# Reordering the recurrent stage of a two-layer graph network with experts: rows transposed half a step ahead, old states in two banks

## The chip, the cores and the metric

The kernel runs on one core of one Trainium2 chip. The metric is the device time of one execution, in microseconds (us). The core's engines each work through a queue of their own in program order, and wait for each other on semaphores: TensorE (PE), VectorE (DVE), ScalarE (ACT), GpSimd (POOL), SyncE (SP, here only DMA issues).

## The reference

The input is 64 graphs of 128 nodes with 128 features. Four blocks follow, each added to its input, and each fed with a layer norm of it:

```
x = x + gat(layernorm(x), adj)        # attention over the edges, 8 heads
x = x + ffn16(layernorm(x))           # 16 experts, the best two of each row
x = x + gru(layernorm(x), adj)        # 3 layers, see below
x = x + ffn8(layernorm(x))            # 8 experts, the best two of each row

# gru: for each of 3 layers
m    = h @ weight[i];  aggr = A^T m                     # A = (adj != 0)
r, z = sigmoid(aggr @ wi_r + h @ wh_r + b), sigmoid(aggr @ wi_z + h @ wh_z + b)
n    = tanh(aggr @ wi_n + bi_n + r * (h @ wh_n + bh_n))
h    = (1 - z) * n + z * h
```

## The kernel before

The stages follow one another: attention, first mixture of experts, recurrence (the third block), second mixture, and a last sum. The change touches the recurrence alone. Graphs are taken in groups of four (512 columns), and groups in pairs: group b=0 and b=1 of a pair. There are eight pairs, and `recurrence_steps` makes steps u = -1 to 9. In step u four pairs are under way:

- `R` (pair u) goes through the three layers on PE, ACT and DVE;
- `N` (pair u+1) gets the results of the first mixture added (`combine_l0`, DVE) and its norm worked out (`normal_n` on DVE, `scale_n` on POOL, `normal_xn` on ACT);
- `C` (pair u-1) is done with its layers. Its states are turned back and added to the rows (`take_back`), normed once more (`normal_a`, `scale`, `normal_yg`) and put through the second mixture's gate (`transpose_yg`, `logits`, `choose_first`, `choose_second`, `ranks`, `pick_slots`);
- `L` (pair u-2) is sent: `send_all` on POOL scatters its rows to the experts' places in DRAM with eight indirect DMAs a group (L693). The copy `yg` that is sent has one buffer for each b, so `normal_yg` of a group of C waits until the group of L with the same b has landed.

A step has six **turns**, layer l = 0, 1, 2 by group b = 0, 1; I count them 1 to 6. The order of the code is the order on each engine; no scheduler changes it. On PE a turn is: the message products (L1063), two gate products of the state (L1069, L1072), the aggregation (L1077, after ACT has copied the messages, L1317), a third product of the state (L1082), and three products of the aggregate (L1085 to L1087, after ACT has copied it, L1322). ACT then makes two sigmoids (L1324, L1326) and a tanh (L1328), DVE the five element-wise operations between and behind them (L1817 to L1827). ACT runs the tanh of a turn before the message copy of the next one.

Turns 1 and 2 begin with `turnover`: PE transposes the old state of C (L1046) into the bank of group b, then the normed new rows of R (L1052) into the other bank. ACT copies the first to `back` for DVE's `take_back`, and the second to `hT`, on which the turn's first product waits.

Of the kernel before, what the change touches and what calls it, by code (L numbers as in the profile page):

```python
# [110 lines left out]
def two_layers(nc, x, adj, gat_w, gat_a1, gat_a2, gat_emb, gat_gamma, gat_beta, gate0_w, gate0_b, w1, w2, w3,  # L111
               gru_w, w_ih, w_hh, b_ih, b_hh, gate1_w, gate1_b, v1, c1, v2, c2, out):
    with ExitStack() as ctx:
# [141 lines left out]
        back = one(14)  # L255
# [45 lines left out]
        for k in range(2):  # L301
            tiles[k]["out"] = [sem(f"t{k}_out{j}") for j in range(4)]
        t_in = [sem(f"t_in{j}") for j in range(8)]
        r_combined, r_yTp, r_h0, r_adj, r_mp, r_m, r_aggp, r_agg, r_rz, r_np, r_sig, r_t, r_n, r_backp, r_backc = (
            sem(f"r_{n}") for n in ("combined", "yTp", "h0", "adj", "mp", "m", "aggp", "agg", "rz", "np", "sig", "t",
                                    "n", "backp", "backc"))
# [73 lines left out]

        def turn(G, l):

            return G.u * (2 * LAYERS) + (2 * l + G.b + 1)

# [179 lines left out]
        def _(pool):  # L564
# [185 lines left out]
            def recurrence(R, N, C, L):  # L750
# [17 lines left out]
                if L:  # L768
                    send_all(L[0], 1)
# [6 lines left out]
                if N:  # L776
                    scale_n(N[0])
                    scale_n(N[1])

# [5 lines left out]
        def _(pe):  # L785
# [254 lines left out]
            def turnover(R, C, L, b):  # L1040

                if C:
                    G = C[b]
                    pe.wait_ge(r_h[b], (G.u + 1) * LAYERS)
                    for q in range(Q):
                        ins = pe.transpose(heads[:, b, q * P:(q + 1) * P], hT[:, b, q * P:(q + 1) * P], ident[:, :])  # L1046
                    ins.then_inc(r_backp, 1)
                if R:
                    G = R[b]
                    pe.wait_ge(r_xn, G.g + 1)  # L1050
                    for q in range(Q):
                        ins = pe.transpose(heads[:, 1 - b, q * P:(q + 1) * P], xn[:, b, q, :], ident[:, :])  # L1052
                    ins.then_inc(r_yTp, 1)
                    pe.wait_ge(r_h0, G.g + 1)

            def layer(G, l):
                n = turn(G, l)
                first_one = isinstance(n, int) and n == 1
                bank, state = heads[:, G.b, :], hT[:, G.b, :]
                if l:  # L1060
                    pe.wait_ge(r_h[G.b], G.u * LAYERS + l)
                for q in range(Q):
                    ins = pe.matmul(bank[:, q * P:(q + 1) * P], state[:, q * P:(q + 1) * P], gru_w_sb[:, l, :],  # L1063
                                    start=True, stop=True)
# [14 lines left out]
                ins.then_inc(r_aggp, 1)  # L1079
                if not first_one:  # L1080
                    pe.wait_ge(r_t, n - 1)
                pe.matmul(small[:, :], gru_wT[:, 1, 2, :], state, start=True, stop=True)  # L1082

                pe.wait_ge(r_agg, n)
# [4 lines left out]
            def recurrence(R, N, C, L):  # L1089
                for l in range(LAYERS):  # L1090
                    for b in range(2):
                        if l == 0:
                            turnover(R, C, L, b)
                        if R:
                            layer(R[b], l)
                        if l == 0 and b == 1 and L:
                            ranks(L[1], 1)
                        if C and l == 1 and b == 0:
                            transpose_yg(C[0], 1)
                        if C and l == 1 and b == 1:  # L1100
                            logits(C[0], 1)
                        if C and l == 2 and b == 0:
                            transpose_yg(C[1], 1)
                        if C and l == 2 and b == 1:
                            logits(C[1], 1)
                            ranks(C[0], 1)
# [11 lines left out]
        def _(act):  # L1118
# [20 lines left out]
            def normal_yg(G, k):  # L1139
                act.wait_ge(*((f_shift, 2 * G.g + 2), (g1_shift, G.g + 1))[k])  # L1140
                if k == 0 and early(G, 1):
                    act.wait_ge(c_consts, LATE)
                if not early(G, 2):
                    act.wait_ge(sents[k][G.b], G.u * (2 * Q * 16))
                apart(act)
                for q in range(Q):
# [3 lines left out]
                ins.then_inc(gates[k]["y"], 1)  # L1150
# [168 lines left out]
            def layer(G, l):  # L1319
                n = turn(G, l)  # L1320
                act.wait_ge(r_aggp, n)
                act.copy(agg[:, G.b, :], heads[:, G.b, :]).then_inc(r_agg, 1)  # L1322
                act.wait_ge(r_rz, 2 * n - 1)
                act.activation(gate_r[:, G.b, :], ring[:, 0, :], ACT.Sigmoid, bias=bias_rz[:, 0:1]).then_inc(r_sig, 1)  # L1324
                act.wait_ge(r_rz, 2 * n)
                act.activation(gate_z[:, G.b, :], ring[:, 1, :], ACT.Sigmoid, bias=bias_rz[:, 1:2]).then_inc(r_sig, 1)  # L1326
                act.wait_ge(r_t, n)
                act.activation(cand[:, G.b, :], cand[:, G.b, :], ACT.Tanh, bias=gru_b[:, 0, 2:3]).then_inc(r_n, 1)  # L1328

            def normal_xn(G):  # L1330
                act.wait_ge(n_shift, G.g + 1)
                apart(act)
                for q in range(Q):
                    ins = act.activation(xn[:, G.b, q, :], features(G)(q), ACT.Identity, scale=rstd[:, q:q + 1],
                                         bias=shift[:, q:q + 1])
                ins.then_inc(r_xn, 1)

            def recurrence(R, N, C, L):
                for l in range(LAYERS):
                    for b in range(2):  # L1340
                        if C and l == 0:
                            act.wait_ge(r_backp, C[b].g + 1)
                            if not early(C[b], 1):
                                act.wait_ge(r_back, C[b].g)
                            act.copy(back[:, :], heads[:, b, :]).then_inc(r_backc, 1)
                        if R and l == 0:
                            G = R[b]
                            act.wait_ge(r_yTp, G.g + 1)
                            act.copy(hT[:, b, :], heads[:, 1 - b, :]).then_inc(r_h0, 1)
                            act.copy(by_graph(adj32[:, b, :]), graphs(edges, G.g)).then_inc(r_adj, 1)  # L1350
                        if R:
                            messages(R[b], l)

                        if l == 0 and b == 0:
                            if R:
                                normal_xn(R[1])
                            if L:
                                gap_exp(L[0], 1)
                        if l == 1 and b == 0:
                            if L:  # L1360
                                gap_exp(L[1], 1)
                            if C:
                                normal_yg(C[0], 1)
                        if C and l == 1 and b == 1:
                            copy_ygT(C[0], 1)
                        if C and l == 2 and b == 0:
                            normal_yg(C[1], 1)
                        if l == 2 and b == 1:
                            if N:
                                normal_xn(N[0])  # L1370
                            if C:
                                copy_ygT(C[1], 1)
                        if R:
                            layer(R[b], l)
# [23 lines left out]
        def _(dve):  # L1398
# [382 lines left out]
            def combine(G, layer):  # L1781

                ch = Chain(dve, r_chain, 1, G.g + layer * NG)
                dve.wait_ge(got_in[G.b], 16 * G.u + (layer * (NG // 2) + 1) * 16)
                x_of = features(G)
                for k in range(2):
# [7 lines left out]
            def combine_l0(G):  # L1794
                combine(G, 0).then_inc(r_combined, 1)
# [11 lines left out]
            def take_back(G):  # L1807

                dve.wait_ge(r_backc, G.g + 1)
                dve.tensor_tensor(graphs(xs, G.g), graphs(xs, G.g), by_graph(back[:, :]), ALU.add).then_inc(r_back, 1)  # L1810

            def layer(G, l):
# [10 lines left out]
                ch.step(dve.tensor_tensor(state, state, z, ALU.mult))  # L1823
# [11 lines left out]
            def recurrence(R, N, C, L):  # L1835
                for l in range(LAYERS):
                    for b in range(2):
# [8 lines left out]
                        if L and l == 0 and b == 0:  # L1846
                            choose_second(L[1], 1, gate1(L[1], CHOOSE1))
# [4 lines left out]
                        if N and l == 1 and b == 0:  # L1852
                            combine_l0(N[0])
                            normal_n(N[0])
                        if l == 1 and b == 1:
# [67 lines left out]
```

## Time and profile before

| | us |
|---|---|
| median of three runs (lowest to highest) | 1584.77 (1582.98 to 1585.9) |
| the profiled execution, and its span | 1584.86, 1583.1 |
| recurrence, first state product to the end of the last turn | 741.19 to 1171.45 |
| from there to the first product of the second mixture | 70.7 |

Over the span PE is busy for 82%, DVE 63%, ACT 50%, POOL 47%. A busy PE is not an idle-free one: the ends of its products are modelled, so waits are better read from the start of one product to the start of the next.

### The profile page before, as it was taken

What the parts mean: (1) busy time and instruction counts of PE and PEld (TensorE: products, weight loads), DVE (VectorE), ACT (ScalarE), POOL (GpSimd) and SP (SyncE); (2) the same over time, 40 slices, a digit from 0 to 9 for tenths busy, and PEclk for the clock granted to TensorE, in tenths of its full rate; (3) what the DMA queues carried; (4) which work ended last, traced back from release to release, by engine and by line L of the source; (5) the groups of instructions that cost most, each with busy time, mean ns of one, the idle gap of its engine ahead of it and who ended that gap; (6) DMA issues with size and microseconds to landing.
All of it is one profiled execution on the core that took longest, in us unless ns stands there. A gap on an engine that the chain in (4) does not pass through costs nothing.

```text
span 1583.1 us, 38746 instructions
## 1 busy us (share of the span) xinstructions
PE 1301.4 (82%) x9448; PEld 1030.7 (65%) x9479; DVE 992.4 (63%) x3339; ACT 790.9 (50%) x1869; POOL 743.1 (47%) x914
## 2 busy tenths in 40 slices
PE   4999999999978989993998898888851699999930
PEld 1777776777767879992555555455531599999920
DVE  3477878778766757672667777676755244444445
ACT  2666666666654334442555555555531355555510
POOL 3126565666656666661013445335345445555420
PEclk9999999999988999996999999999985799999965
DMA  5401111111012233325000111010001122222246
GB/s 145 157 14 49 35 47 34 47 34 32 21 47 66 84 103 97 93 78 169 27 14 28 44 38 52 29 40 27 16 25 41 56 68 66 67 66 67 66 132 206
DMA packets 117583, 100.02 MB, mean 63 GB/s; under 512 B 16736, under 2 KB 106368, under 8 KB 117504
## 3 DMA queue, kind: packets, MB, share of 16 engines
q1 hardware_dynamic: 86288, 49.20, 11.3%
q0 software_dynamic: 17568, 37.31, 7.1%
q10 hardware_dynamic: 13648, 12.58, 2.5%
q8 instruction: 34, 0.56, 0.1%
q14 instruction: 45, 0.37, 0.1%
HBM read 55.95 MB, written 43.09 MB: 63 GB/s over the span
## 4 chain that ended last, share of the span: by engine, by line
PE 45%; DVE 17%; POOL 13%; issue 11%; ACT 6%; DMA 5%; DVEq 1%; SPq 1%; ACTq 0%; another core or an unknown queue 0%; POOLq 0%
PE ring L1020 10%; PE heads L1031 10%; POOL rows L693 6%; PE small L1020 3%; DMA wide<-pairs 3%; DVE stats L1419 2%; PE ring L1085 2%; POOL rstd L661 2%; PE ring L1087 2%; PE tp L1010 2%; PE heads L869 2%; PE ring L1086 2%; DMA pairs<-wide,x_tile 2%; DVE xs L1788 1%; ACT yg L1147 1%
## 5 line engine op out<-in xcount | busy, mean ns | idle before, releaser
L736 POOL DMA_INDIRECT pairs<-wide,x_tile x280 | 278.0, 993 | 220.2 <-DVE wide L1770 136.4
L693 POOL DMA_INDIRECT rows<-yg,slot_u x256 | 259.5, 1014 | 103.3 <-issue 64.3
L1020 PE MATMUL ring<-wide 128*128 128x128 f32 x1680 | 234.4, 283 | 5.2 <-DVE wide L1745 3.5
L1031 PE MATMUL heads<-w_sb,wide 128*128 x1664 | 232.2, 276 | 0.6 <-DVE wide L1768 0.4
L1020 PEld LDWEIGHTS ring<-wide 128*128 128x128 f32 x1680 | 208.4, 195 | 13.8 <-issue 6.1
L1031 PEld LDWEIGHTS heads<-w_sb,wide 128*128 128x128 f32 x1664 | 209.0, 193 | 1.0 <-issue 1.0
L1745 DVE COPY wide<-w_sb 128x512 f32 x280 | 121.8, 435 | 140.2 <-PE ring L1020 71.2
L1306 ACT ACTIVATE wide<-ring,c_cols 128x128 f32<-128x128 f32 x408 | 116.4, 369 | 87.6 <-PE ring L1020 85.6
L869 PE MATMUL heads<-values_all,wide 128*128 128x128 f32 x1024 | 143.5, 284 | 0.1
L869 PEld LDWEIGHTS heads<-values_all,wide 128*128 128x128 f32 x1024 | 126.2, 194 | 0.3 <-issue 0.3
L832 PE MATMUL ring<-sel,s_parts 80*128 80x128 bf16 x1024 | 123.4, 220 | 0.0
L1186 ACT ACTIVATE ring<-ring 128x512 f32<-128x512 f32 x128 | 74.2, 580 | 89.3 <-PE ring L832 89.1
L1010 PE MATMUL tp<-ident,x_tile 128*128 128x128 f32 x280 | 80.0, 286 | 34.5 <-DMA x_tile<-rows 31.8
L832 PEld LDWEIGHTS ring<-sel,s_parts 80*128 80x128 bf16 x1024 | 90.2, 98 | 22.9 <-issue 5.2
L764 POOL TENSOR_TENSOR rstd<-var_eps,minus_half 128x4 f32<-128x4 f32 x16 | 16.5, 1034 | 187.4 <-DVE var_eps L1805 187.4
L1788 DVE SCALAR_TENSOR_TENSOR xs<-wide,gate_all,xs 128x128 f32 (+1 forms) x256 | 72.5, 347 | 46.1 <-DMA wide<-pairs 42.0
L661 POOL TENSOR_TENSOR rstd<-var_eps,minus_half 128x4 f32<-128x4 f32 x48 | 52.1, 1086 | 85.2 <-DVE var_eps L1486 84.8
L1817 DVE SCALAR_TENSOR_TENSOR wide<-small,gru_b,wide 128x512 f32<-128x512 f32 x48 | 35.9, 749 | 85.2 <-ACT wide L1324 85.2
L1559 DVE TENSOR_REDUCE rowmax<-ring 128x4 f32<-128x512 f32 x64 | 44.3, 693 | 67.5 <-remote 49.0
L1147 ACT ACTIVATE yg<-xs,shift,rstd 128x256 f32 (+1 forms) x128 | 66.3, 589 | 38.7 <-POOL shift L757 33.1
L1193 ACT ACTIVATE wide<-ring 128x512 f32<-128x512 f32 x128 | 75.6, 590 | 10.9 <-PE ring L856 2.4
L1770 DVE TENSOR_TENSOR wide<-heads,c_rows 128x128 f32<-128x128 f32 x136 | 39.6, 291 | 64.1 <-PE heads L1031 61.3
(254 smaller groups left out, 2793.1 us busy)
## 6 DMA issues: line engine op xcount, KB each, us to landing
x_tile<-rows SPq DMA_DIRECT2D x280, 66.0 KB
wide<-pairs SPq DMA_DIRECT2D x16, 512.0 KB, 3.9
wide<-pairs ACTq DMA_DIRECT2D x16, 512.0 KB, 4.4
pairs<-wide,x_tile POOLq DMA_INDIRECT x280
xs<-in_x_dram SPq DMA_DIRECT2D x16, 256.0 KB, 3.0
adj_in<-in_adj_dram SPq DMA_DIRECT2D x16, 256.0 KB, 3.4
w_sb<-in_L_ffn_w_dram SPq DMA_DIRECT2D x2, 2048.0 KB, 13.0
rows<-yg,slot_u POOLq DMA_INDIRECT x256, 2.3
```

The source lines that it names most:

```text
L661: pool.tensor_tensor(rstd3[:, :], var_eps3[:, :], minus_half[:, :], ALU.pow).then_inc(gates[k]["rstd"], 1)
L693: pool.indirect_dma_start(rows[layer], bass.IndirectOffsetOnAxis(ap=slot_u[:, G.b, q, k:k + 1], axis=0), yg[:, G.b, q, k, :], None).then_i ...
L736: pool.indirect_dma_start(results[k], bass.IndirectOffsetOnAxis(ap=x_tile[:, a.m, D:D + 1].bitcast(U32), axis=0), y_tiles[k][:, a.m % Y_BU ...
L832: return pe.matmul(bank[:, cols], s_parts[0:KP, G.b, cols], sel[0:KP, H + h, :], start=False, stop=stop, skip_group_check=again)
L869: ins = pe.matmul(heads[:, q // 2, c:c + P], probs[:, h % 2, q * P:(q + 1) * P], values_all[:, G.b, v:v + P], start=True, stop=True, skip_ ...
L1010: pe.transpose(xT_bank(a, k), x_tile[:, a.m, 0:D], ident[:, :]).then_inc(t_["xTp"], 1)
L1020: ins = pe.matmul(bank[:, c * P:(c + 1) * P], w_nows[k][:, a.m % W_BUFS[k], c * P:(c + 1) * P], xT_tile[:, a.m % 4, :], start=True, stop=True)
L1031: ins = pe.matmul(bank, hidTs[k][:, a.m % 4, c * P:(c + 1) * P], w_out[:, bass.ds(e, 1), c, :], start=(c == 0), stop=(c == C - 1))
L1147: ins = act.activation(yg[:, G.b, q, :, 0:D], features(G)(q).rearrange("p (k f) -> p k f", k=1) .broadcast_to([P, 2, D]), ACT.Identity, sc ...
L1306: ins = act.activation(hidTs[k][:, a.m % 4, cols], h_banks[a.m % 4][:, cols], ACT.Gelu, bias=c1_cols[:, bass.ds(e * (H1 // P) + c, 1)])
L1745: dve.tensor_copy(w_nows[k][:, a.m % W_BUFS[k], :], w_in[:, bass.ds(e, 1), :].rearrange("p a h -> p (a h)")).then_inc(t_["w"], 1)
L1788: ins = dve.scalar_tensor_tensor(x_of(q), got[:, G.b, q, k, :], weight(G, q, k), x_of(q), ALU.mult, ALU.add)
```

## The change

Line numbers of the changed kernel lie a few above those of before (L1069 for L1063, L1083 for L1077, L1092 for L1082, L1097 for L1085).

- The new rows of R are transposed earlier: those of b=0 in turn 6 of the step before, those of b=1 in turn 1, each behind the aggregation. ACT copies them to `h_in`, a new place (in `adj_in`, which is free by then), from which the first layer reads its state; `hT` keeps the old state for longer.
- The old states are transposed behind the third state product of turns 1 and 2, into `tp` (b=0) and `tp3` (b=1), and DVE adds them from there; `back` and ACT's copy to it are gone. `ranks` of L waits for `tp` to be read.
- ACT's two norms of rows (`normal_xn`, `normal_yg`) are mostly cut into halves, one behind the sigmoids of a turn and one between the message copy and the aggregate copy of the next; `normal_yg` of C[1] starts in turn 4, which was turn 5. The aggregate's copy comes before other copies.
- DVE cuts `combine_l0` in halves, and takes the gate's steps in other turns.
- POOL sends C[0] at the end of its own step, not at the start of the next.

The core of the diff:

```diff
-            def turnover(R, C, L, b):
...
+            def new_state(G):
+                pe.wait_ge(r_xn, G.g + 1)
+                for q in range(Q):
+                    ins = pe.transpose(heads[:, G.b, q * P:(q + 1) * P], xn[:, G.b, q, :], ident[:, :])
+                ins.then_inc(r_yTp, 1)
+
+            def old_state(G):
+                pe.wait_ge(r_h[G.b], (G.u + 1) * LAYERS)
+                if not early(G, 2):
+                    pe.wait_ge((gates[1]["ranked"], gates[1]["lg"])[G.b], G.g - 1)
+                for q in range(Q):
+                    ins = pe.transpose((tp, tp3)[G.b][:, q * P:(q + 1) * P], hT[:, G.b, q * P:(q + 1) * P], ident[:, :])
+                ins.then_inc(r_backp, 1)
...
             def recurrence(R, N, C, L):
                 for l in range(LAYERS):
                     for b in range(2):
+                        if R:
+                            layer_a(R[b], l)
+                        if R and l == 0 and b == 0:
+                            new_state(R[1])
+                        if N and l == 2 and b == 1:
+                            new_state(N[0])
+                        if L and l == 0 and b == 1:
+                            if C:
+                                pe.wait_ge(r_back, C[0].g + 1)
+                            ranks(L[1], 1)
...
+                        if R:
+                            layer_b(R[b], l)
+                        if C and l == 0:
+                            old_state(C[b])
+                        if R:
+                            layer_c(R[b], l)
...
 # ScalarE, inside the loops over l and b
+                        if R and l == 0 and b == 0:
+                            normal_xn(R[1])
+                        if C and l == 1 and b == 0:
+                            normal_yg(C[0], 1, other_half)
+                        if C and l == 2 and b == 0:
+                            normal_yg(C[1], 1, other_half)
...
+                        if C and l == 0 and b == 1:
+                            normal_yg(C[0], 1, one_half)
+                        if C and l == 1 and b == 1:
+                            normal_yg(C[1], 1, one_half)
+                        if C and l == 2 and b == 0:
+                            gap_exp(C[0], 1)
...
+                        if R:
+                            candidate(R[b], l)
 # GpSimd
-                if L:
-                    send_all(L[0], 1)
                 if C:
                     scale(C[0])
...
                     scale_n(N[1])
+                if C:
+                    send_all(C[0], 1)
 # VectorE
-                dve.tensor_tensor(graphs(xs, G.g), graphs(xs, G.g), by_graph(back[:, :]), ALU.add).then_inc(r_back, 1)
+                dve.tensor_tensor(graphs(xs, G.g), graphs(xs, G.g), by_graph((tp, tp3)[G.b][:, :]), ALU.add).then_inc(r_back, 1)
```

Three places of the order, all in step u=7. First PE in turn 1, before (L1046 is the old state, L1052 the new rows, `r_h0` says that ACT has copied them):

```order
L1046 MATMUL heads<-ident,wide 128x128 [waits r_hA]
L1046 MATMUL heads<-ident,wide 128x128 x3
L1052 MATMUL heads<-ident,values_all 128x128 [waits r_xn]
L1052 MATMUL heads<-ident,values_all 128x128 x3
L1063 MATMUL heads<-gru_w_sb,wide 128x128 [waits r_h0]
L1063 MATMUL heads<-gru_w_sb,wide 128x128 x3
L1069 MATMUL ring<-wide,gru_wT 128x512 [waits r_sig]
L1072 MATMUL ring<-wide,gru_wT 128x512 [waits r_sig]
L1077 MATMUL heads<-wide 128x128 [waits r_adj,r_m]
```

and in the changed kernel (L1048 now transposes the rows of the *other* group, for turn 2):

```order
L1069 MATMUL heads<-gru_w_sb,adj_in 128x128 [waits r_h0]
L1069 MATMUL heads<-gru_w_sb,adj_in 128x128 x3
L1075 MATMUL ring<-adj_in,gru_wT 128x512 [waits r_sig]
L1078 MATMUL ring<-adj_in,gru_wT 128x512 [waits r_sig]
L1083 MATMUL heads<-wide 128x128 [waits r_adj,r_m]
L1083 MATMUL heads<-wide 128x128 x3
L1048 MATMUL heads<-ident,values_all 128x128 [waits r_xn]
L1048 MATMUL heads<-ident,values_all 128x128 x3
L1092 MATMUL small<-adj_in,gru_wT 128x512 [waits r_t]
L1057 MATMUL tp<-ident,wide 128x128 [waits g1_ranked,r_hA]
L1057 MATMUL tp<-ident,wide 128x128 x3
L1097 MATMUL ring<-wide,gru_wT 128x512 [waits r_agg]
```

Both transposes moved from the front of the turn to places behind the aggregation. Second ACT at the seam of turns 4 and 5, before (`sent3` counts landed rows of L's group b=1, `g1_shift` the scale for C[1]):

```order
L1326 ACTIVATE wide<-ring,bias_rz 128x512 [waits r_rz]
L1328 ACTIVATE wide<-wide,gru_b 128x512 [waits r_t]
L1317 COPY wide<-heads 128x512 [waits r_mp]
L1147 ACTIVATE yg<-xs,shift,rstd 128x2x128 [waits g1_shift,sent3]
L1147 ACTIVATE yg<-xs,shift,rstd 128x2x128 x3
L1322 COPY wide<-heads 128x512 [waits r_aggp]
```

and in the changed kernel:

```order
L1354 ACTIVATE wide<-ring,bias_rz 128x512 [waits r_rz]
L1171 ACTIVATE yg<-xs,shift,rstd 128x2x128 [waits g1_shift,sent3]
L1171 ACTIVATE yg<-xs,shift,rstd 128x2x128
L1359 ACTIVATE wide<-wide,gru_b 128x512 [waits r_t]
L1342 COPY wide<-heads 128x512 [waits r_mp]
L1171 ACTIVATE yg<-xs,shift,rstd 128x2x128 x2
L1347 COPY wide<-heads 128x512 [waits r_aggp]
```

The first two of the four norms moved ahead of the tanh of turn 4 and the message copy of turn 5, and their wait with them. Third POOL at the start of the step, before:

```order
L686 COPY yg<-pair_no 128x8 [waits w_chain,g1_slot]
L693 DMA rows<-yg,slot_u 67584x132 [waits s_numbered]
L693 DMA rows<-yg,slot_u 67584x132 x7
L661 TENSOR_TENSOR rstd<-var_eps,minus_half 128x4 [waits g1_var,g1_y]
L757 TENSOR_TENSOR shift<-less_mean,rstd 128x4 [waits g1_rstd]
L674 COPY wgt<-egap 128x4 [waits g1_egap]
```

and in the changed kernel:

```order
L665 TENSOR_TENSOR rstd<-var_eps,minus_half 128x4 [waits g1_var,g1_y]
L761 TENSOR_TENSOR shift<-less_mean,rstd 128x4 [waits g1_rstd]
L678 COPY wgt<-egap 128x4 [waits g1_egap]
L679 TENSOR_TENSOR wgt<-ones_q,egap 128x4 [waits w_chain]
L680 COPY wsum<-wgt 128x4 [waits w_chain]
L683 COPY gate_all<-wgt 128x8 [waits w_ready]
L690 COPY yg<-pair_no 128x8 [waits w_chain,g1_slot]
L697 DMA rows<-yg,slot_u 67584x132 [waits s_numbered]
```

The block of eight sends ahead of the first scale (L661) is gone from here; it stands at the end of the step before.

## Rows read from the trace of the kernel before

**Rows 1.** Windows by step: bounds, length, busy PE PEld DVE ACT POOL, PEclk, DMA
```profile
741.19:791.60 50.41, 46.89 (x181) 26.64 (x181) 25.79 (x56) 25.97 (x45) 1.69 (x4) 0.95 0.07 25
791.60:843.82 52.22, 47.43 (x210) 28.23 (x210) 34.67 (x108) 30.00 (x55) 5.56 (x8) 1.00 0.06 19
...
1007.81:1062.81 55.00, 47.75 (x212) 28.28 (x212) 40.59 (x139) 30.10 (x57) 24.70 (x34) 1.00 0.12 39
...
1119.63:1171.45 51.82, 46.68 (x205) 27.45 (x205) 33.14 (x110) 27.00 (x49) 23.61 (x32) 1.00 0.07 22
```
**Rows 2.** Timeline of step u=5, waits: start, duration, engine, line [idle before, releaser]
```profile
1007.81 1.16 PE L1063 MATMUL heads<-gru_w_sb,wide 128*128 128x128 f32 x8 [1.82 <-ACT wide L1349]
1011.54 1.65 ACT L1334 ACTIVATE values_all<-xs,shift,rstd 128x128 f32 x4 [1.94 <-POOL shift L766]
1013.80 1.12 PE L1085 MATMUL ring<-wide,gru_wT 128*128 128x512 f32 x2 [1.36 <-ACT wide L1322]
1019.21 1.16 PE L1063 MATMUL heads<-gru_w_sb,wide 128*128 128x128 f32 x8 [1.70 <-ACT wide L1349]
1048.92 1.12 PE L1085 MATMUL ring<-wide,gru_wT 128*128 128x512 f32 x2 [2.25 <-ACT wide L1322]
```
**Rows 3.** Timeline of PE, turn 4 of the same step, which has no wait
```profile
1033.80 0.60 PE L881 MATMUL tp<-ident,yg 128*128 128x128 f32 x4
1034.24 1.06 PE L1063 MATMUL heads<-gru_w_sb,wide 128*128 128x128 f32 x8
...
1036.85 1.05 PE L1077 MATMUL heads<-wide 128*128 128x128 f32 x8
1037.74 1.02 PE L1082 MATMUL small<-wide,gru_wT 128*128 128x512 f32 x2
1038.60 1.10 PE L1085 MATMUL ring<-wide,gru_wT 128*128 128x512 f32 x2
...
1041.26 0.95 PE L888 MATMUL tp<-gate_sb,wide 128*128 128x8 f32 x8
1042.07 1.14 PE L1063 MATMUL heads<-gru_w_sb,wide 128*128 128x128 f32 x8
```
**Rows 4.** Timeline of ACT beside it: tanh of turn 3, message copy, second sigmoid
```profile
1034.80 0.72 ACT L1328 ACTIVATE wide<-wide,gru_b 128x512 f32<-128x512 f32 x1 [0.97 <-DVE wide L1820]
1035.43 0.57 ACT L1317 COPY wide<-heads 128x512 f32<-128x512 f32 x1
...
1040.60 0.69 ACT L1326 ACTIVATE wide<-ring,bias_rz 128x512 f32<-128x512 f32 x1 [0.17 <-PE ring L1086]
```
**Rows 5.** Timeline, turns 3 to 5: from the slots of L[1] to the norm of C[1]
```profile
1026.39 1.14 PE L1063 MATMUL heads<-gru_w_sb,wide 128*128 128x128 f32 x8
...
1032.39 0.17 DVE L1548 CAST slot_u<-slot_f 128x8 uint32<-128x8 f32 x1 [0.25 <-DVE slot_f L1544]
1032.78 0.20 POOL L686 COPY yg<-pair_no 128x8 uint32 x1 [2.34 <-DVE slot_u L1548]
...
1043.24 0.95 POOL L693 DMA_INDIRECT rows<-yg,slot_u  x1 [0.31 <-issue]
...
1046.33 2.07 ACT L1147 ACTIVATE yg<-xs,shift,rstd 128x256 f32 x4 [2.49 <-POOL shift L757]
```
**Rows 6.** Timeline behind the last turn: sends of the last groups, second mixture's first product
```profile
1192.46 1.05 POOL L693 DMA_INDIRECT rows<-yg,slot_u  x1 [0.83 <-POOL yg L686]
...
1235.74 0.95 POOL L693 DMA_INDIRECT rows<-yg,slot_u  x1 [0.30 <-issue]
...
1240.78 0.45 PE L1010 MATMUL tp<-ident,x_tile 128*128 128x128 f32 x1 [23.66 <-DMA x_tile<-rows]
```
**Rows 7.** A longer wait of PE elsewhere, and windows at a reduced clock
```profile
442.57 0.88 PE L881 MATMUL tp<-ident,yg 128*128 128x128 f32 x4 [3.05 <-ACT yg L1147]
...
446.00:450.00 4.00, 4.00 (x25) 3.39 (x25) 1.13 (x9) 1.71 (x4) 3.16 (x4) 0.54 0.16 51
...
1064.00:1068.10 4.10, 4.10 (x12) 2.17 (x12) 3.02 (x20) 2.16 (x6) 1.21 (x2) 0.58 0.00 0
```

More of the change, by code:

```diff
@@ L1038, in mixture, with layer_a @@
                     tile_steps(pe, T, work)
-            def turnover(R, C, L, b):
[L1042 to L1056, printed above, removed]
+            def new_state(G):
[10 more added lines that the diff above has]
+                ins.then_inc(r_backp, 1)
+            def layer_a(G, l):
                 n = turn(G, l)
                 first_one = isinstance(n, int) and n == 1
-                bank, state = heads[:, G.b, :], hT[:, G.b, :]
+                bank, state = heads[:, G.b, :], state_in(G, l)
                 if l:
                     pe.wait_ge(r_h[G.b], G.u * LAYERS + l)
+                else:
+                    pe.wait_ge(r_h0, G.g + 1)
                 for q in range(Q):
@@ L1079, in layer, with layer_b, layer_c @@
                 ins.then_inc(r_aggp, 1)
+            def layer_b(G, l):
+                n = turn(G, l)
+                first_one = isinstance(n, int) and n == 1
                 if not first_one:
                     pe.wait_ge(r_t, n - 1)
-                pe.matmul(small[:, :], gru_wT[:, 1, 2, :], state, start=True, stop=True)
+                pe.matmul(small[:, :], gru_wT[:, 1, 2, :], state_in(G, l), start=True, stop=True)
+            def layer_c(G, l):
+                n = turn(G, l)
                 pe.wait_ge(r_agg, n)
@@ L1137, in normal_h, with normal_yg @@
                 ins.then_inc(f_norm, 1)
[L1139 to L1146, printed above, removed]
+            def normal_yg(G, k, qs=range(Q)):
+                if 0 in qs:
+                    act.wait_ge(*((f_shift, 2 * G.g + 2), (g1_shift, G.g + 1))[k])
+                    if k == 0 and early(G, 1):
+                        act.wait_ge(c_consts, LATE)
+                    if not early(G, 2):
+                        act.wait_ge(sents[k][G.b], G.u * (2 * Q * 16))
+                    apart(act)
+                for q in qs:
                     ins = act.activation(yg[:, G.b, q, :, 0:D], features(G)(q).rearrange("p (k f) -> p k f", k=1)
@@ L1338, in recurrence @@
             def recurrence(R, N, C, L):
+                one_half, other_half = range(Q // 2), range(Q // 2, Q)
                 for l in range(LAYERS):
                     for b in range(2):
[L1341 to L1350, printed above, removed]
@@ L1351, in recurrence @@
                         if R:
                             messages(R[b], l)
[L1354 to L1363, printed above, removed]
@@ L1822, in layer @@
                 dve.wait_ge(r_sig, 2 * n)
-                ch.step(dve.tensor_tensor(state, state, z, ALU.mult))
+                ch.step(dve.tensor_tensor(state, state_in(G, l), z, ALU.mult))
                 dve.wait_ge(r_n, n)
```

116 lines of the change are left out of this document (72 added, 44 removed).

## Prediction

> **What bounds the kernel now.** I read the windows by step first. A full step (one with R, N, C and L, u = 2 to 6) takes 55.0 us in the shown case [rows 1]; from the end of the second row, 843.82, to the start of the last, 1119.63, five of them took 275.8, or 55.2 each. PE is the busiest engine, with 47.75 of 55.00 by modelled ends, DVE has 40.59, ACT 30.10, POOL 24.70 [rows 1].
>
> Then the timeline, start to start. A turn without a wait takes PE 7.02 (1034.24 to 1041.26), four transposes 0.44 (1033.80 to 1034.24), the gate's logits 0.81 (1041.26 to 1042.07) [rows 3]. A full step has six turns, six groups of transposes (two old states, two new rows, two for the gate) and two of logits: 42.12 + 2.64 + 1.62 = 46.4. So 55.2 - 46.4 = 8.8 us of a step is waiting. Four rows show most of it: 1.82 and 1.70 before the first products of turns 1 and 2, for ACT's copy of the new state; 1.36 in turn 1, where the aggregate's copy stands behind ACT's four norms (1.65); 2.25 in turn 5, where it stands behind the norm of C[1] [rows 2]. Together 7.13. The bound is thus PE plus waits for ACT, and one of these waits is really POOL's: the norm of C[1] had itself waited 2.49 for POOL's scale [rows 5].
>
> **The change part by part.** Names A, B, C for a turn's parts on PE: A is the messages, two gate products and aggregation, 3.50 long (1034.24 to 1037.74); B the third state product, 0.86; C the three products of the aggregate, 2.66 [rows 3].
>
> *Transposes and state copies (turns 1 and 2).* No product is added or removed on PE: 46.4 stays. What goes is the wait for the copy, since that is made half a step earlier, beside A to C of another turn. The old state's transposes now stand between B and C and give the aggregate's copy 0.44 more of cover, the new rows' another 0.44. ACT loses two copies to `back`, near 0.57 each by the message copy, off the path. Of 1.82 + 1.36 + 1.70 = 4.88 I keep one new wait. In turn 1 the transposes of R[1] come 3.50 after the turn's start, and need ACT's four norms. A tanh starts 1.00 after the end of its own turn on PE (1034.80 against 1033.80 [rows 3, 4]), the message copy 0.63 later and 0.57 long, so ACT comes to the norms 2.20 after the turn's start and ends them at 3.85 [rows 2, 4]: 0.35 late. DVE's `take_back` now waits for the transposes in front of the turn's own five operations; queued behind it is the first of these, which waits for a sigmoid anyhow, that starts over 1 us after C. Its cover is the sigmoid; if DVE comes late there, the cost is in the fourth rival.
>
> *Norms of C[1] (turns 4 and 5).* Here a wait gets worse. The norm needs POOL's scale, which stands behind the eight sends of L[1], and their landing, since they leave from the same buffer. The sends need slots that DVE makes in turn 2 in both orders, behind the same operations; POOL stood idle 2.34 for them [rows 5], so that taking L[0] out of its way does not start them earlier. In the shown step the norm could start 19.94 after turn 3's start (1046.33 - 1026.39 [rows 5]). I keep that number.
>
> When does ACT now ask for it? Turn 3 takes 7.02 + 0.44 + 0.81 = 8.27. In turn 4, C starts 3.50 + 0.86 = 4.36 later, and the second sigmoid ends 2.69 after that (1040.60 + 0.69 - 1038.60 [rows 3, 4]): 15.32 after turn 3's start. ACT then waits 4.62. Queued behind it are the tanh of turn 4 and the message copy of turn 5, and for the latter waits PE. Half the norm takes 1.03 (2.07/2 [rows 5]), the tanh starts at 20.97, the copy 0.63 later, ends at 22.17. PE could start the aggregation of turn 5 at 8.27 + 7.02 + 2.61 = 17.90 (2.61 is 1036.85 - 1034.24 [rows 3]). So the wait of turn 5 grows from 2.25 to about 4.3, and comes earlier in the turn. Its bounds: 2.3, if the norm came 2 us sooner, and 5.5, if POOL's block (11.4 from L686 to the end of the last send [rows 5]) ran 10% slower.
>
> *Sends of C[0] at the end of the step, DVE's new order.* POOL's block overlaps turn 6 and turns 1 and 2 of the next step, where PE does not wait for it as long as it is over when ACT wants the norm of C[0]. DVE ends the norm of N[1] about 1 us before the step does; some 3 us of small work on POOL and the block of 11.4 [rows 5] then end about 14 into the next step (an estimate). ACT asks behind the second sigmoid of turn 2, at 7.90 + 0.35 + 3.50 + 0.86 + 0.44 + 2.69 = 15.7. DVE's operations are the same ones in other turns; I allow 0.2 a step for small lateness.
>
> *Sum per step.* 46.4 + 0.35 + 4.3 + 0.2 = 51.25, which is 3.9 less than 55.2: -19.6 for five steps. The first step has 50.41; its work is 6 x 7.02 and two groups of transposes, 43.0, and a clock of 0.95 [rows 1] costs about 0.05 x 50.4 = 2.5: 46, so -4.4. The second has no L, so no sends of L[1] and no long wait: 46.4 + 0.35 and 0.65 for small waits, 47.4 against 52.22, -4.8. The last has no N, 51.25 - 0.44 = 50.8 against 51.82, -1.0. Together -29.8.
>
> *Behind the last turn.* Four blocks of sends followed the last turn, one behind the other; the second began at 1192.46, 21.0 after it, the last send went out at 1235.74, and the second mixture's first transpose waited for it until 1240.78 [rows 6]. In the new order the first block begins within the last step, so the second can begin when DVE has its slots, about 15 after the end. Some of the 5 to 6 us is lost again in the gate's chain, which is as serial as before: I take -4, between 0 and -6.
>
> *The clock.* PE's two levels are 1.2 and 2.4 GHz. In the full step shown the clock was 1.00 with waits up to 2.25 [rows 1, 2]. A wait of 3.05 elsewhere was followed by transposes that took 0.88 for four where 0.60 is usual [rows 3, 7], and by 0.54 until 450.00: 7.4 us from 442.57. Once in the recurrence it fell, to 0.58 for 4.1 us [rows 7]. A fall thus costs between 4.1 x 0.42 = 1.7 and 7.4 x 0.46 = 3.4 us of PE's time. A wait of 4.3 is longer than all of these; there are six (u = 2 to 7). Between none and all of them, 0 to 20 us, I take four falls at 2 us, nearest to the fall that happened in this very stage: +8.
>
> The Trainium skill (TensorE: Matmul & The Clock Gate, section on HAM oscillation) says that a wait between bursts of products sends the clock to its lower level every time that it recurs, so that the price is paid per wait and not once. By this rule all six would fall; the trace agrees as far as the 3.05 wait goes, and has none of 4 us inside the recurrence.
>
> Sum: -29.8 - 4 + 8 = -25.8. The profiled execution took 1584.86, practically the median of 1584.77, so 1559.
>
> **The rivals.**
> *The clock falls at each of the six waits, at the higher price.* For it: both longer waits and the rule above. Against: 2.25 never did it in this stage. Time: 1584.9 - 33.8 + 20 = 1571 to 1572.
>
> *The long wait of turn 5 does not arise*, because slots or sends come sooner than I think. For it: POOL has half of a step free (24.70 of 55.00 [rows 1]). Against: it was idle for the slots, and these stay where they were. Then 6 x 4.3 and the clock's 8 go: 1559 - 34 = 1525.
>
> *A second wait of the same kind, in turn 2, and the time is slower.* The block of C[0] now stands behind both `scale_n`, the second of which waits for DVE's norm of N[1] (turn 5) and ACT's of N[0] (turn 6). If the block slips, the scale of C[0] behind it slips, ACT waits in turn 2 ahead of a tanh, and PE's turn 3 with it. Each us later than about 1.5 to 2 us of spare costs a us in six steps. Slower than before needs 26 / 6 = 4.3 more a step; a wait of 4.3 and a fall of the clock behind it (1.7) would give 1559 + 6 x 6 = 1595, more if DVE lags too. For it: two blocks of 11.4 a step, in a ring with DVE and ACT. Against: POOL would still be idle for half of the step.
>
> *The gain is spent in small waits*, no one of them large: DVE has 40.59 us of work [rows 1] in a step of 51, and its chain of five operations and the tanh leave little between turns. ACT's message copy ends 2.20 after a turn's start, and PE wants it at 2.61, so lateness over 0.4 is paid at once. Six turns with 0.6 more each take back 3.6 of a step's 3.9: about 1584.
>
> **How the numbers follow.** My forecast has 0.50, the clock at each wait 0.20, the missing wait 0.10, the second wait 0.09, the small waits 0.11. What this kernel can tell from no change is about 0.2%, or 3 us: 1582 to 1588. Faster takes the first three and 0.07 of the small waits (those that take back less than all): 0.87. Same gets 0.04 of them, slower 0.09. The range leaves out the missing wait and the second one, 0.19: from 1546 (no fall of the clock, -34, and the tail at its best, rounded) to 1576 (six falls, tail 0).
>
> **What would show it.** In the changed trace: turns 1 and 2 of a full step with first products that follow the turn before without a wait, at most 0.4 at the transposes of turn 1; a full step of 51 to 54 us; ACT's first norm of C[1] waiting 4 to 5 us in turn 4 for POOL, and PE 4 to 4.5 before turn 5's aggregation; windows behind it at about half clock in most steps; the second step (no L) near 47; the first send of the last step's third group some 4 us sooner after the last turn. I am wrong if PE's aggregation of turn 5 waits for something else or not at all, if a wait shows up in turns 2, 3 or 6, or if DVE's first operation of a turn regularly comes after the sigmoid it needs.

## The result and the profile after

| | us |
|---|---|
| before, median (lowest to highest) | 1584.17 (1582.98 to 1585.9) |
| after, median (lowest to highest) | 1558.05 (1555.91 to 1558.75) |
| ratio, 95% interval | 0.9832 [0.9815, 0.9849] |
| the profiled execution of after, its span | 1555.91, 1554.1 |

The change makes the kernel 26 us faster. (The profiled execution is the fastest of the four; its span is 29.0 below that of before.) Its windows by step, in the columns of [rows 1] and for the same four steps:

```profile
740.33:786.27 45.94, 45.94 (x176) 26.95 (x177) 25.06 (x62) 24.55 (x43) 2.77 (x6) 0.93 0.08 25
786.27:832.79 46.52, 46.39 (x211) 28.70 (x210) 35.89 (x113) 29.31 (x55) 4.70 (x8) 1.00 0.07 22
...
990.23:1043.72 53.49, 49.67 (x214) 30.40 (x212) 40.39 (x138) 29.51 (x56) 23.82 (x35) 0.94 0.12 40
...
1096.07:1146.80 50.73, 46.89 (x210) 28.21 (x209) 33.28 (x102) 27.44 (x50) 26.24 (x39) 1.00 0.07 23
```

The first two steps are 4.5 and 5.7 us shorter. The five full steps run from 832.79 to 1096.07, 263.28 or 52.66 each, where it was 55.2. The last is 1.1 shorter. The recurrence went from 430.3 to 406.5 us. PE's busy time is no smaller in the full step (49.67 for 47.75): its clock is 0.94 there, and slower products are busy for longer.

Next the waits of PE over the recurrence from the third step on: of before, and of after. The columns are the waiting line, the line that ended it, us in total, times, the longest.

```profile
PE heads L1063 <- ACT wide L1349: 20.4, 12, 1.8
PE ring L1085 <- ACT wide L1322: 19.3, 11, 2.2
```

```profile
PE heads L1083 <- ACT wide L1342: 21.6, 8, 3.6
```

The twelve waits for the new state's copy are gone, and so are those for the aggregate's copy. One wait is new: the aggregation (L1083) for the message copy, six times in turn 5 (the other two of the eight are short), in total a little more than either of the old ones. The timeline of step u=5 shows how it comes about (turn 3 starts at 1006.30, turn 5 at 1021.62, turn 6 at 1036.26):

```profile
992.84 1.05 PE L1083 MATMUL heads<-wide 128*128 128x128 f32 x8
994.02 0.66 PE L1048 MATMUL heads<-ident,values_all 128*128 128x128 f32 x4
...
1006.30 1.05 PE L1069 MATMUL heads<-gru_w_sb,wide 128*128 128x128 f32 x8
...
1012.99 0.20 POOL L690 COPY yg<-pair_no 128x8 uint32 x1 [4.85 <-DVE slot_u L1595]
1014.02 1.05 POOL L697 DMA_INDIRECT rows<-yg,slot_u  x1 [0.83 <-POOL yg L690]
...
1025.28 0.20 POOL L761 TENSOR_TENSOR shift<-less_mean,rstd 128x4 f32<-128x4 f32 x1
...
1025.73 1.09 ACT L1171 ACTIVATE yg<-xs,shift,rstd 128x256 f32 x2 [4.08 <-POOL shift L761]
1026.72 0.71 ACT L1359 ACTIVATE wide<-wide,gru_b 128x512 f32<-128x512 f32 x1
1027.34 0.56 ACT L1342 COPY wide<-heads 128x512 f32<-128x512 f32 x1
...
1027.95 2.08 PE L1083 MATMUL heads<-wide 128*128 128x128 f32 x8 [3.56 <-ACT wide L1342]
1029.82 1.06 PE L885 MATMUL tp<-ident,yg 128*128 128x128 f32 x4
1030.68 1.91 PE L1092 MATMUL small<-wide,gru_wT 128*128 128x512 f32 x2
...
1133.85 1.16 PE L1083 MATMUL heads<-wide 128*128 128x128 f32 x8 [3.46 <-ACT wide L1342]
```

The last row is the same place of the last step. POOL waits for DVE's slots of L[1], sends, scales C[1]; ACT stands 4.08 before the norm of C[1], with the tanh of turn 4 and the message copy of turn 5 behind it; PE waits 3.56 for that copy. The next products then take twice as long: eight of the aggregation 2.08, where 1.05 is usual, two state products 1.91 for 1.02. PE runs at the lower of its two levels, and the window from 1030.00 to 1034.00 has a granted clock of 0.59:

```profile
1030.00:1034.00 4.00, 4.00 (x10) 2.09 (x9) 2.22 (x11) 1.29 (x3) 0.00 (x0) 0.59 0.00 0
```

This happens after five of the six waits; after the last (3.46 at 1133.85) the aggregation takes 1.16, and the clock of that whole step is 1.00. In the five full steps it is 0.97 in three and 0.94 in two, so the falls are not of one length.

Behind the last turn the second block of sends now begins at 1162.43, 15.6 after the end (21.0 before), and the second mixture's first transpose comes 65.0 after it (1211.81 - 1146.80), where it was 69.3 [rows 6]:

```profile
1162.43 1.05 POOL L697 DMA_INDIRECT rows<-yg,slot_u  x1 [0.83 <-POOL yg L690]
...
1211.81 0.45 PE L1014 MATMUL tp<-ident,x_tile 128*128 128x128 f32 x1 [24.80 <-DMA x_tile<-rows]
```

### The profile page after: what moved, and what is told of

Read it like the earlier page. It is cut to its first block, busy times and chain, and to the rows that moved or that the text cites. A ratio compares the mean times of both kernels' runs of the same rounds, so it can differ in the third digit from the quotient of the medians.

```text
span 1554.1 us, 38764 instructions
## 1 busy us (share of the span) xinstructions
PE 1302.8 (84%) x9478; PEld 1041.0 (67%) x9479; DVE 994.4 (64%) x3339; ACT 784.8 (51%) x1853; POOL 738.5 (48%) x914
## 4 chain that ended last, share of the span: by engine, by line
PE 36%; POOL 7%; issue 7%; DVE 6%; DMA 5%; ACT 2%; DVEq 1%; SPq 0%; POOLq 0%; ACTq 0%
PE heads L1035 9%; PE ring L1024 9%; POOL rows L697 5%; PE small L1024 3%; DMA wide<-pairs 3%; DMA pairs<-wide,x_tile 2%; PE heads L1083 2%; PE tp L1014 2%; PE small L1092 2%; PE ring L1097 2%; PE ring L1098 1%; PE ring L1099 1%; DVE xs L1836 1%; POOL pairs L740 1%; PE heads L1069 1%
## 5 line engine op out<-in xcount | busy, mean ns | idle before, releaser
L697 POOL DMA_INDIRECT rows<-yg,slot_u x256 | 256.0, 1000 | 103.3 <-issue 64.6
L1083 PEld LDWEIGHTS heads<-wide 128*128 128x128 f32 x384 | 54.0, 207 | 49.2 <-ACT wide L1342 38.4
```

The source lines that it names most:

```text
L697: pool.indirect_dma_start(rows[layer], bass.IndirectOffsetOnAxis(ap=slot_u[:, G.b, q, k:k + 1], axis=0), yg[:, G.b, q, k, :], None).then_i ...
L1083: ins = pe.matmul(bank[:, q * P:(q + 1) * P], msg[:, G.b, q * P:(q + 1) * P], adj32[:, G.b, q * P:(q + 1) * P], start=True, stop=True)
```

## The experiments

**The norm of C[1] a turn later.** The theory was that the wait of turn 5 is only a matter of where ACT asks for the norm. Edit to the changed kernel (ACT; PE's transposes and logits of C[1], and the new rows of N[0], follow within turn 6):

```diff
-                        if C and l == 1 and b == 1:
-                            normal_yg(C[1], 1, one_half)
                         if C and l == 2 and b == 0:
                             gap_exp(C[0], 1)
-                        if N and l == 2 and b == 0:
-                            normal_xn(N[0], one_half)
+                            normal_yg(C[1], 1, one_half)
```

> The changed kernel with the norm of C[1] asked for later: its first half stands behind the sigmoids of turn 5 (was turn 4), its second half and the transposes of it in turn 6, the logits at the end of turn 6; the whole norm of N[0] in turn 6, its transposes behind the third state product. My theory (the wait of about 4.3 us in turn 5 comes from ACT asking too early for rows that POOL is still sending): the wait and the falls of the clock go, a full step takes 47 to 48.5 us, the time 1522 to 1540, faster than both kernels. Rival 1 (DVE and POOL are nearly as full as PE, so another wait takes its place): a step of 51 or more, 1548 to 1558. Rival 2 (the wait has another cause): it stays, 1558.

Measured: 1517.99 us (1516.83 to 1519.7), 0.9577 [0.9563, 0.9592] of before. It beats both kernels, and by more than was expected (1522 at best). Its waits of PE from the third step on, and two of its steps:

```profile
PE heads L1083 <- ACT wide L1343: 0.7, 2, 0.4
```

```profile
974.63:1022.32 47.69, 47.29 (x214) 28.50 (x214) 40.29 (x139) 29.23 (x54) 24.64 (x34) 1.00 0.15 45
1022.32:1070.00 47.68, 47.29 (x214) 28.51 (x214) 40.29 (x139) 29.22 (x54) 24.64 (x34) 1.00 0.08 28
```

PE hardly waits any more, the clock stays at 1.00, and these two steps, the longest of the five full ones, are 1.3 above the 46.4 of their products. Up to PE's first transposes behind the last turn the recurrence takes 374.7 (741.69 to 1116.40), which is 31.7 less than in after (406.4, 740.33 to 1146.74). From start to start, the aggregation of turn 5 begins 6.23 to 6.38 after its turn in after, where it takes 2.61 without a wait [rows 3]: 22.2 for the six steps. The next run finds 9.3 for the falls of the clock; together 31.5. The second mixture's first transpose also comes 6.5 us sooner behind the last turn.

**The wait filled with products.** To price the clock by itself: three products in the place of the wait, that nobody reads.

```diff
+                if fill:
+                    pe.wait_ge(gates[1]["ranked"], fill.g)
+                    for _ in range(FILL):
+                        pe.matmul(tp[:, :], gru_wT[:, 1, 0, :], state, start=True, stop=True)
```

> The changed kernel with three 512-column fp32 products that nobody reads (2.6 us of PE, into a bank that is free there) in front of turn 5's aggregation, in the six steps that have the long wait; they fit into its 4.3 us. Theory (the clock falls after the wait and costs 1.5 to 3 us in five of six steps): the granted clock stays at 1.00 in the full steps, 6 to 10 us less than the changed kernel, 1548 to 1552. Rival (the half clock is hidden, since ACT or POOL end the step anyhow): clock 1.00 but the same time, 1556 to 1560. Rival (the products stand in the way): slower, over 1562.

Measured: 1546.14 us (1545.15 to 1549.89), 0.9765 [0.9752, 0.9778], so 11.9 less than after, with more work on PE, and a little below the range that was expected. In turn 5 of step u=5, the filling and the wait that is left:

```profile
1018.32 2.74 PE L1083 MATMUL tp<-wide,gru_wT 128*128 128x512 f32 x6
1022.02 1.16 PE L1088 MATMUL heads<-wide 128*128 128x128 f32 x8 [0.96 <-ACT wide L1347]
```

The whole of that turn as a window, from its first product to that of turn 6, in step u=2 and in step u=5:

```profile
862.28:874.31 12.03, 11.12 (x49) 6.44 (x48) 7.32 (x23) 6.47 (x14) 4.33 (x6) 1.00 0.09 31
...
1015.71:1027.81 12.10, 11.14 (x50) 6.46 (x48) 7.15 (x23) 6.49 (x14) 4.34 (x6) 1.00 0.08 28
```

The same turns of after, without the filling:

```profile
863.76:877.08 13.32, 9.86 (x44) 6.64 (x42) 7.34 (x23) 6.58 (x14) 4.34 (x6) 0.87 0.08 27
...
1021.62:1036.26 14.64, 11.08 (x43) 7.03 (x42) 7.43 (x23) 6.57 (x14) 4.35 (x6) 0.77 0.07 24
```

Products and wait together last as long as the wait alone did, yet the turn is 1.29 shorter in one step and 2.54 in the other: this is the price of a fall of the clock here, and it is not the same each time. From u=2 to u=7 the turn takes 13.32, 14.79, 13.57, 14.64, 13.51 and 12.01 in after, and 12.03, 12.09, 12.23, 12.10, 12.09 and 11.99 with the filling. The five falls together took 9.3, or 1.9 each; the sixth wait, behind which none came, cost the same either way. The 11.9 by which the medians differ is not this price alone: in the two profiled executions, whose spans differ by 9.7, the recurrence is 8.0 shorter (406.4 against 398.4), because turn 3 of two steps became longer (9.1 for 8.2), and the rest of the 9.7 lies ahead of the recurrence and behind it.

**POOL's scale ahead of the sends.** If the norm waits for POOL's scale, and this only stands behind the sends of L[1], it may help to put it ahead.

```diff
                 if C:
                     scale(C[0])
+                    scale(C[1])
                 if L:
                     send_all(L[1], 1)
-                if C:
-                    scale(C[1])
```

> The changed kernel with POOL's scale of C[1] ahead of the sends of L[1], not behind. Theory (two things end the wait for the norm of C[1] within 1 us: the scale behind the sends, and the landing of the sends from the same buffer): the wait in turn 4 shrinks by 0.3 to 1 us only and is then ended by the DMA, 1552 to 1558. Rival (the scale alone ends it): the wait is gone, steps near 47.5, 1525 to 1535.

Measured: 1569.53 us (1568.49 to 1570.46), 0.9907 [0.9892, 0.9922]: 11.5 slower than after. The expectation was wrong. POOL and ACT in step u=5, whose turn 3 starts at 1010.83:

```profile
1015.96 1.01 POOL L665 TENSOR_TENSOR rstd<-var_eps,minus_half 128x4 f32<-128x4 f32 x1 [5.62 <-DVE var_eps L1533]
...
1019.82 1.05 POOL L697 DMA_INDIRECT rows<-yg,slot_u  x1 [0.83 <-POOL yg L690]
...
1031.41 1.09 ACT L1171 ACTIVATE yg<-xs,shift,rstd 128x256 f32 x2 [5.25 <-DMA rows<-yg,slot_u]
...
1033.64 2.08 PE L1083 MATMUL heads<-wide 128*128 128x128 f32 x8 [4.73 <-ACT wide L1342]
```

POOL now waits 5.62 for C[1]'s variance, and the sends begin 8.99 after turn 3's start, where they began 7.72 after it (1014.02 - 1006.30). The norm needs their landing as well, since they leave from the buffer that it writes: all six long waits of ACT end with the landing, 5.25 instead of 4.08. In after one of the six did, too. The clock is 0.94 in all five full steps here; in three of after's it is 0.97. From the first send to the norm it is 11.59 here, where the landing ends the wait (1031.41 - 1019.82), and 11.71 in after, where the scale does (1025.73 - 1014.02). Scale and landing thus come at practically the same time there: with the sends where they are, an earlier scale alone could give about 0.1 (an estimate from these two numbers).

**The transposes alone.** The kernel before, with the new transposes, `h_in` and the two banks for the old states, but norms, gate and sends in their old places.

```diff
+                        if R and l == 0 and b == 0:
+                            new_state(R[1])
+                        if N and l == 2 and b == 1:
+                            new_state(N[0])
...
+                        if C and l == 0:
+                            old_state(C[b])
```

> The kernel before with the moved transposes alone (new rows half a step ahead into h_in, old states behind the third state product into two banks that DVE reads); norms, gate steps and sends stay in their old places. Theory (the gain comes from the waits of turns 1 and 2, and the new order of the norms makes the wait of turn 5 longer): those waits go, that of turn 5 stays near 2.2, a new one of about 1 us in turn 1 for the bank that the slots are read from; full step 51 to 52, time 1550 to 1560, as good as the whole change. Rival (the new order of norms, gate and sends brings the gain): 1570 or more.

Measured: 1597.87 us (1596.91 to 1598.75), 1.0084 [1.0068, 1.0099]: slower than before, where a gain was expected. Its waits of PE from the third step on, and turn 1 of one step (start 1011.30):

```profile
PE heads L1048 <- ACT values_all L1362: 24.8, 6, 4.5
PE ring L1097 <- ACT wide L1345: 15.6, 12, 2.3
PE heads L1083 <- ACT wide L1340: 1.6, 6, 0.3
```

```profile
1015.84 0.16 DVE L1828 TENSOR_SCALAR var_eps<-moments 128x4 f32<-128x4 f32 x1
...
1016.09 1.01 POOL L768 TENSOR_TENSOR rstd<-var_eps,minus_half 128x4 f32<-128x4 f32 x1 [17.71 <-DVE var_eps L1828]
...
1017.61 1.65 ACT L1362 ACTIVATE values_all<-xs,shift,rstd 128x128 f32 x4 [4.30 <-POOL shift L770]
...
1019.31 1.12 PE L1048 MATMUL heads<-ident,values_all 128*128 128x128 f32 x4 [4.26 <-ACT values_all L1362]
1020.22 1.92 PE L1092 MATMUL small<-adj_in,gru_wT 128*128 128x512 f32 x2
```

The rows of R[1] are wanted a turn earlier, but their variance is taken where it was, 4.7 us into that turn; POOL's scale and ACT's norm follow, and PE stands in front of them in the middle of the turn. The clock falls behind this wait as well (two state products 1.92).

**The transposes, and one set of moments earlier.** If that is the reason, one more edit should pay for it all: DVE takes the moments of N[1] (the sums behind their mean and variance) in turn 5 instead of turn 6, as the changed kernel does. Otherwise as the last kernel.

```diff
                             if N:
                                 combine_l0(N[1])
-                        if N and l == 2 and b == 1:
-                            normal_n(N[1])
+                                normal_n(N[1])
```

> The kernel before with the transposes moved (as in the run of the transposes alone, 1597.87 us) and one more edit: VectorE takes the moments of N[1] behind the combine of N[1], at the end of turn 5, instead of in turn 6. Theory: the 4.3 to 4.5 us that TensorE waited in turn 1 of each step in that run is the moments of N[1] coming late (VectorE had the variance at 4.7 us after the start of turn 1, GpSimd's scale and ScalarE's norm behind it need 3.3 us more). The moments taken 3.6 us earlier shorten that wait to below 1 us and spare the half clock that followed it: 6 x (3.5 + 2) = 33 us less, 1560 to 1578 us. Rival: the 1.7 us of moments stand now ahead of VectorE's gate steps of turn 6, the last state comes later by that much, and the wait turns up again in turn 1 or 2 behind the state: 1585 to 1600 us.

Measured: 1562.15 us (1561.87 to 1562.3), 0.9846 [0.983, 0.9863]: 35.7 less than without the edit. The variance, the norm and the transposes now (turn 1 starts at 1045.46):

```profile
1046.19 0.16 DVE L1828 TENSOR_SCALAR var_eps<-moments 128x4 f32<-128x4 f32 x1
...
1048.86 1.65 ACT L1362 ACTIVATE values_all<-xs,shift,rstd 128x128 f32 x4
...
1050.56 0.66 PE L1048 MATMUL heads<-ident,values_all 128*128 128x128 f32 x4 [0.39 <-ACT values_all L1362]
```

The wait is 0.39 instead of 4.26. The waits of turn 5 for the aggregate's copy stay, up to 2.25. Inside the recurrence these two edits have the whole effect of the change: it takes 407.1 us (741.50 to 1148.55), where it is 406.5 in after, though with other waits. What is left is mostly behind the last turn: the second mixture's first transpose comes 68.9 after it (1217.44), as late as before.

**The rest alone.** The changed kernel with the transposes back in front of turns 1 and 2 (PE's part; `old_state`, ACT's copies and `take_back` are put back as well):

```diff
...
+                        if l == 0:
+                            turnover(R, C, L, b)
                         if R:
                             layer_a(R[b], l)
-                        if R and l == 0 and b == 0:
-                            new_state(R[1])
-                        if N and l == 2 and b == 1:
-                            new_state(N[0])
...
```

> The changed kernel with the new and old states' transposes, the copy to the spare bank and the adjacency copy back where the kernel before has them (ahead of turns 1 and 2); norms, gate steps, the halves of the combines and the sends stay in their new order. Theory (the two halves of the change need each other): TensorE's three waits of turns 1 and 2 (4.9 us a step) are back, and so is the longer wait of turn 5 (3.5 instead of 2.25 us, with a half clock behind it in most steps): 1584 + 6 x (1.3 + 1.9) = 1603, given 1590 to 1605 us. Rival 1 (the two halves simply add): the transposes alone cost 13.7 us, both together gain 26.1, so the rest alone would gain 40: 1544 us, given 1540 to 1552. Rival 2 (the new order is worth something by itself, since the norms of R[1] and N[0] are ready earlier and the transposes of turns 1 and 2 wait less): 1565 to 1580 us.

Measured: 1586.02 us (1583.96 to 1586.86), 0.9992 [0.9983, 1.0002]: no change. That is below the range of the theory, far from the sum of two halves, and above the range of the second rival too. Its waits of PE from the third step on:

```profile
PE heads L1081 <- ACT wide L1333: 21.4, 6, 3.7
PE heads L1067 <- ACT wide L1374: 20.8, 12, 1.9
```

The second line is that of before (20.4), the first that of after (21.6). The waits are the ones that the theory named, but it left out two things. A full step is 56.7 long (841.51 to 1124.84 for five), 1.5 more than before, not 3.2: turns 5 and 6 together do take about 3.2 more, with their falls of the clock, but turn 1 is 9.85 in four of the five, where it was 11.3 to 11.6, because its wait for the aggregate's copy went in exchange (19.3 of before hold those of turns 1 and 5). And the stretch from the last turn to the second mixture's first transpose is 64.4 (1177.70 to 1242.13), 4.9 less than before, while it was 69.0 with the transposes alone. The recurrence is 6.2 longer than before (436.5 for 430.3); the sooner end hides it in the total. The gain behind the last turn thus belongs to the rest of the change; which of its parts brings it was not tried alone.

| transposes | moments, norms, gate, sends | us |
|---|---|---|
| old | old | 1584 |
| new | old | 1597.9 |
| new | moments of N[1] early, else old | 1562.2 |
| old | new | 1586.0 |
| new | new | 1558.1 |
| new | new, norm of C[1] a turn later | 1518.0 |

## Why the prediction was right

It said 1559, and 1558.05 came. The mechanism was the one described. That the total agrees to 1 us is in part luck: the profiled pair, by which its parts can be checked, fell by 29.0 and the medians by 26.1, where 25.8 was forecast, and several sizes were off in opposite directions.

- *Turns 1 and 2 lose their waits.* Right: 20.4 us of waits for the state's copy became none. The transposes of R[1] came 3.79 after the start of turn 1 (994.02 - 990.23), 0.29 late; predicted 0.35. ACT's norm began 2.09 after the turn's start, where 2.20 was forecast. What I did not see is what this rests on. I placed the norm by ACT's queue alone; that DVE ends the norm of N[1] about 1 us before the step (0.7 in the trace) I used for POOL's sends only. With the moments left in turn 6 the same move costs 13 us (transposes alone); with them in turn 5 it gains 22. The prediction filed this edit under "the same ones in other turns".
- *Turn 5's wait grows.* Right in place and cause, somewhat too large in size: from start to start 3.6 to 3.8 for 4.3 (as PE's idle time, 3.46 to 3.60). Nearly the whole difference is that the norm started 19.43 after turn 3's start, not 19.94. The landing of the sends, which the prediction names, nearly binds there too.
- *The clock.* Taken: four falls of 2 us, 8. Found: five falls of 1.3 to 2.7, 9.3 by the filled wait, turn by turn. So the term was nearly right, and its count and its price were each a little off. In a full step this is 1.9 where 8/6 = 1.3 was taken; the wait, 3.7 instead of 4.3, gave it back, so that the full step, 51.25 and 1.3, together 52.6, came out at 52.66. The rival "the clock falls at each of six" was nearer in the count, but its 20 us were twice what the falls took. The Trainium skill (TensorE: Matmul & The Clock Gate, section on HAM oscillation) says that the price of such a gap is paid each time it recurs. Five of the six waits agree with it, the sixth does not, and with the gap filled the clock is 1.00 in all these steps.
- *What the prediction read of the clock before.* Wrong: "once in the recurrence it fell" and "2.25 never did it in this stage". In step u=6 of before it fell twice, behind a wait of 1.82 (the fall of [rows 7]) and behind one of 2.24:

```profile
1062.81 1.16 PE L1063 MATMUL heads<-gru_w_sb,wide 128*128 128x128 f32 x8 [1.82 <-ACT wide L1349]
1063.81 1.64 PE L1069 MATMUL ring<-wide,gru_wT 128*128 128x512 f32 x2
...
1104.05 1.12 PE L1085 MATMUL ring<-wide,gru_wT 128*128 128x512 f32 x2 [2.24 <-ACT wide L1322]
1105.01 1.87 PE L1086 MATMUL ring<-wide,gru_wT 128*128 128x512 f32 x2
...
1097.20:1108.86 11.66, 9.42 (x35) 4.99 (x34) 4.69 (x13) 5.11 (x9) 4.79 (x6) 0.85 0.05 17
```

The second made turn 5 last 11.66, where the step before has 9.97. The first, from which the 1.7 us were worked out, cost almost nothing: turn 1 of that step takes 11.55 for 11.40, since the wait for the aggregate's copy that otherwise follows was filled by the slower products.
- *First, second, last step.* 45.94, 46.52, 50.73 for 46, 47.4, 50.8. The terms of the first add up to 45.5, not 46 (43.0 and 2.5). My 0.65 for small waits in the second step was not needed. For the last step the clock's term held another 1.3, which did not come: it had no fall.
- *Behind the last turn.* -4.3 for -4; the second block of sends 15.6 after the end, predicted about 15.
- *The range.* Its lower end, 1546, is 3 below what its terms give (1584.9 - 29.8 - 6 = 1549).
- *Sends and POOL's order.* I treated the move of C[0]'s sends as one of POOL's order. In POOL's own queue the end of a step and the start of the next are neighbours, so the sequence of its work is the same; only the slots and weights come earlier. The rival of a second wait in turn 2 had little ground: ACT waits there for the scale of C[0] only in the last step of after, 0.67 us, and turn 3 takes 8.76 for 8.2. In the shorter steps of the kernel with the later norm it does so in three (turn 3 8.6 to 8.9).

The rival without a wait in turn 5 (1525) was near in its price, though the wait goes for another reason than sooner slots or sends: when the norm of C[1] is asked for a turn later, 1518 comes out.

## What to carry to other kernels

When a step is moved ahead, follow its whole supply chain back, over every engine: here the transposes lost 13 us until the variance, three engines away, moved with them, and then gained. An engine that waits early in its queue makes everything behind it late. The cure that worked here was to ask later, when the operand is there, and this one placement was worth more (40 us) than the change itself (26). A wait's price on TensorE is more than its length: add what the clock takes behind it, and price that by filling the wait with products and comparing turn by turn (9.3 us for the five falls here, where the medians differ by 11.9).

## What the runs showed of the hardware

Not the length of a wait alone decides whether the clock falls. In before, a wait of 1.82 in turn 1 had a fall behind it in step u=6 and none in u=5 and u=7; one of 2.24 to 2.25 in turn 5 had one in u=6 and none in u=4 and u=5. With the moments taken early, PE waited 2.25 in turn 5 of three steps; behind two of these the clock fell, behind the third it did not. The turn from its first product to the next turn's, with the fall and without:

```profile
1025.57:1037.23 11.66, 9.41 (x35) 5.23 (x35) 5.04 (x13) 5.11 (x9) 4.79 (x6) 0.85 0.15 55
1079.24:1089.22 9.98, 7.73 (x35) 4.46 (x34) 4.70 (x13) 5.11 (x9) 4.80 (x6) 1.00 0.06 20
```

The fall cost 1.68 there. In after a wait of 3.46 had none, and in the kernel with the rest alone one of 1.93 was followed by state products at 1.91 for two. What else decides was not tried, nor why the falls in after took 1.3 to 1.4 us in three steps and 2.5 to 2.7 in two. A fall of the clock costs least where a wait would follow anyhow (0.15 in turn 1 of u=6 of before, 1.69 in its turn 5).
